# ScalarE's order in the pass of an attention and expert kernel, and the joins of transposed 16-bit planes as one copy each

### What does this kernel compute?

```python
xn = layernorm(x)                                   # x: 2 x 512 x 512, fp32
q, k, v = xn @ wq.T, xn @ wk.T, xn @ wv.T           # 32 query heads, 8 key/value heads, 128 wide
s = q k^T / sqrt(128), causal, within a window of 64
attn = (softmax(s) @ v) @ wo.T
top2 = top_k(xn @ W_gate + b_gate, 2)               # 8 experts
ffn = mean over top2 of relu(xn @ W_e[e] + b_e[e])
out = x + attn + ffn
```

### What was edited?

Each join of two planes is one copy of 1024 values in place of two copies of 512 with a semaphore between them. In step 3 ScalarE copies the query item first, ahead of the exponential. The join of the second expert tile's rows moves from the end of step 2's list to ahead of `p_joined(g, 1)`. The casts of the third expert tile's weights move from the end of step 4 to behind the exponential of step 5.

```diff
@@ rows_joined
                 act.wait_ge(xt_in, g * (16 * MP) + 16 * (c + 1))
-                joined = planes[1][:, :].rearrange("p (a c h) -> p a c h", a=KC, h=2)
-                nc.scalar.copy(joined[:, :, :, 0], xgT_planes[:, 0:KC, :]).then_inc(x_low, 1)
-                act.wait_ge(x_low, g * MP + c + 1)
-                nc.scalar.copy(joined[:, :, :, 1], xgT_planes[:, KC:2 * KC, :]).then_inc(x_joined, 1)
+                nc.scalar.copy(planes[1][:, :].rearrange("p (a c h) -> p a c h", a=KC, h=2),
+                               xgT_planes[:, :, :].rearrange("p (h a) c -> p a c h", h=2)).then_inc(x_joined, 1)
@@ p_joined
-                joined = pT[:, :, :, :].rearrange("p j h q -> p (j h q)").bitcast(u16).rearrange("p (a c h) -> p a c h", a=4, h=2)
-                nc.scalar.copy(joined[:, :, :, 0], pT_planes[b][:, 0:4, :]).then_inc(pt_low, 1)
-                act.wait_ge(pt_low, g * T + u + 1)
-                nc.scalar.copy(joined[:, :, :, 1], pT_planes[b][:, 4:8, :]).then_inc(pt_out, 1)
+                nc.scalar.copy(pT[:, :, :, :].rearrange("p j h q -> p (j h q)").bitcast(u16).rearrange("p (a c h) -> p a c h", a=4, h=2),
+                               pT_planes[b][:, :, :].rearrange("p (h a) c -> p a c h", h=2)).then_inc(pt_out, 1)
@@ a_step
-                ahead = int(s in OUT_AHEAD)
+                ahead = int(s in OUT_AHEAD or s == 3)
...
                     nc.scalar.activation(pr[:, s % 2, :, :], pr[:, s % 2, :, :], ACT.Exp).then_inc(p_exp, 1)
+                if s == 5:
+                    act.wait_ge(y_mm, tile(g, 2))
+                    for name in ("e2a", "e2b"):
+                        hi(name, arrived(g, name, last))
...
                     for name in ("e1a", "e1b"):
                         hi(name, arrived(g, name, last))
+                    rows_joined(g, 1, last)
                     p_joined(g, 1)
-                if tile_at(JOIN_STEP, s, last) is not None:
+                if s > 2 and tile_at(JOIN_STEP, s, last) is not None:
                     rows_joined(g, JOIN_STEP[s], last)
...
-                if s == 4:
-                    act.wait_ge(y_mm, tile(g, 2))
-                    for name in ("e2a", "e2b"):
-                        hi(name, arrived(g, name, last))
```

More of the change, by code:

```diff
@@ L244, in build @@
         pt_mm, pt_out = sem("pt_mm"), sem("pt_out")
-        p_split, pt_low = sem("p_split"), sem("pt_low")
+        p_split = sem("p_split")
         p_turned = [sem("p_turned0"), sem("p_turned1")]
@@ L250, in build @@
         xg_in = [sem("xg_in0"), sem("xg_in1")]
-        xt_in, x_low, x_joined = sem("xt_in"), sem("x_low"), sem("x_joined")
+        xt_in, x_joined = sem("xt_in"), sem("x_joined")
         x_hi, x_kept, x_lo = sem("x_hi"), sem("x_kept"), sem("x_lo")
```

### What does the profiler show before the change?

The page is one execution under the profiler, slowest core; times in us unless marked ns, Lnnn a source line. Parts: engine busy times, 40 slices in busy tenths (PEclk is TensorE's granted clock), DMA queues, the critical chain, the costliest instruction groups (busy, mean ns, idle before and its releaser), DMA issues.

```text
span 660.6 us, 9846 instructions
## 1 busy us (share of the span) xinstructions
PE 644.4 (98%) x3164; PEld 539.3 (82%) x3164; DVE 377.3 (57%) x774; ACT 382.9 (58%) x638; POOL 300.4 (45%) x279
## 2 busy tenths in 40 slices
PE   8999999899999999999999999999999999999997
PEld 8888887688888887788878888788888887788885
DVE  6623168543777267743877278744876286732553
ACT  4661277644775466834774367745774377646752
POOL 3272167420954165621854067423863086424533
PEclk9999999799999999999999999999999999999999
DMA  8554859545795469645885569535985569534444
GB/s 295 200 208 177 224 147 206 128 86 173 167 230 109 115 177 207 158 85 173 199 198 111 134 185 234 123 65 188 233 181 107 169 147 240 109 74 158 101 118 153
DMA packets 129860, 107.23 MB, mean 162 GB/s; under 512 B 88241, under 2 KB 103601, under 8 KB 129841
## 3 DMA queue, kind: packets, MB, share of 16 engines
q1 hardware_dynamic: 124064, 92.58, 52.3%
q0 software_dynamic: 5776, 14.42, 11.0%
HBM read 69.23 MB, written 17.04 MB: 131 GB/s over the span
## 4 chain that ended last, share of the span: by engine, by line
PE 61%; issue 12%; DMA 7%; DVE 7%; ACT 6%; POOL 5%; SPq 2%; POOLq 0%; ACTq 0%; DVEq 0%
PE p_item L1210 21%; PE p_out L1348 11%; PE p_item L1255 6%; DMA stage<-in_we 5%; PE p_out L1354 5%; PE p_o L1365 5%; PE p_scores L1405 3%; PE p_y L1210 3%; DMA pT_planes<-p_planes 2%; POOL w_e_lo L511 2%; PE p_scores L1441 1%; DVE p_planes L1126 1%; ACT pT L767 1%; PE p_item L1271 1%; ACT ring L796 1%
## 5 line engine op out<-in xcount | busy, mean ns | idle before, releaser
L511 POOL TENSOR_TENSOR w_e_lo<-stage,w_e_hi 128x1024 fp32r<-128x1024 f32 x46 | 110.3, 2434 | 158.9 <-ACT w_e_hi L648 158.9
L1210 PE MATMUL p_item<-xT_hi,w_q_hi 128*128 128x512 f32 x256 | 108.0, 422 | 0.0
L1210 PE MATMUL p_item<-xT_hi,w_q_lo 128*128 128x512 f32 x256 | 100.8, 394 | 0.0
L1210 PE MATMUL p_item<-xT_lo,w_q_hi 128*128 128x512 f32 x256 | 100.3, 392 | 0.0
L1348 PE MATMUL p_out<-w_o_hi,oT_hi 128*128 128x512 f32 x252 | 99.2, 394 | 0.2
L1348 PE MATMUL p_out<-w_o_lo,oT_hi 128*128 128x512 f32 x252 | 98.2, 390 | 0.0
L1063 DVE TENSOR_TENSOR acc<-p_out,acc 128x512 f32<-128x512 f32 x63 | 43.2, 686 | 87.5 <-PE p_out L1354 87.5
L1365 PE MATMUL p_o<-pT,v 128*128 128x256 f32 x256 | 67.3, 385 | 5.9 <-ACT pT L769 5.9
L1354 PE MATMUL p_out<-w_o_hi,oT_lo 128*128 128x512 f32 x252 | 67.6, 390 | 0.0
L517 POOL TENSOR_TENSOR carry<-iota_e 128x1 f32<-128x1 f32 x69 | 17.6, 255 | 108.8 <-ACT y L822 61.9
L1405 PEld LDWEIGHTS p_scores<-kT,qT 128*128 128x128 f32 x448 | 59.0, 194 | 8.7 <-issue 5.1
(11 more groups left out here) (202 smaller groups left out, 1315.6 us busy)
## 6 DMA issues: line engine op xcount, KB each, us to landing
stage<-in_we SPq DMA_DIRECT2D x46, 512.0 KB, 4.5
stage<-in_wq SPq DMA_DIRECT2D x16, 512.0 KB, 5.8
stage<-in_wo SPq DMA_DIRECT2D x16, 512.0 KB, 7.7
be_b<-in_be SPq DMA_DIRECT2D x23, 256.0 KB, 3.7
v_rows<-qT SPq DMA_DIRECT2D x16, 256.0 KB, 2.1
v<-v_rows SPq DMA_DIRECT2D x16, 256.0 KB, 3.5
y_rows<-y POOLq DMA_DIRECT2D x3, 768.0 KB, 6.2
acc<-in_x SPq DMA_DIRECT2D x8, 256.0 KB, 9.0
```

Source lines behind the costliest of these rows:

```text
L511: nc.gpsimd.tensor_tensor(lo_ap, staged(name), F(hi_ap), ALU.subtract).then_inc(w_split, 1)
L1210: ins = nc.tensor.matmul(out_ap, a, b, start=(n == 1), stop=(n == 3 * len(terms)))
```

### What were the times without the change?

| | |
|---|---|
| time, median of 3 | 656.6 us (656.39 to 660.66) |
| profiled execution | 662.7 us, span 660.6 us |
| PE busy | 644.4 us (98%) |
| PEld busy | 539.3 us (82%) |
| DVE busy | 377.3 us (57%) |
| ACT busy | 382.9 us (58%) |
| POOL busy | 300.4 us (45%) |
| mean granted clock of TensorE | 0.994 of full speed |

### Did it help?

Faster: a run takes 0.56% less time than it did.

The changed kernel takes 654.6 us (median of 10 runs, 652.73 to 655.95), the kernel before, on the same chip, 656.86 us (10 runs, 656.03 to 660.66). The ratio is 0.9944 with a 95% interval of 0.9921 to 0.9966: faster by about 0.6%, some 3.7 us. The two medians differ by less, 2.3 us; what follows goes by the ratios and their intervals. On another chip the same kernel gave 0.9938 (0.9917 to 0.9959).

The account below looks back on a forecast made before the run. The prediction took TensorE, 98% busy, as the bound. It summed 3.5 us before the scores and 3.9 us before the value product to 7.4, took off a little to 7 us, giving 649.6 us, range 643.5 to 656.5.

Parts of the forecast that it names:

- faster by over 1%: Outcome class for the whole kernel, given a chance of 0.50, against 0.41 for within 1% and 0.09 for slower by over 1%.
- the query copy (3.5 us): TensorE's scores of step 4: with the query copy first in step 3 their wait should be gone, 3.5 us counted in full.
- some 40 us of ScalarE that mostly lie off the path: Single joins on ScalarE: each ending about 0.5 us earlier, 79 times, some 40 us, mostly off the path.
- The 5.9 us before the value product: TensorE's waits before the product of probabilities with v: about two thirds, 3.9 us, counted as gain.
- moving them behind the exponential frees the join by about 2 us: ScalarE, step 5: two casts of the third tile's weights, 1.05 us each, no longer ahead of the join of pT.
- 0.4 us for waits that return on VectorE and elsewhere: A little taken off the 7.4 us sum, giving 7 us, for waits returning on VectorE, the transposes and GpSimd.
- the longest wait, 2.9 us: Longest single wait before the value product: may have a late transpose behind it, so only two thirds of 5.9 us counted.
- VectorE then also gets its exponentials earlier: Side effect of the new ScalarE order on VectorE, stated with no size.
- If the single copy runs like the cast, each join ends about 0.5 us earlier: ScalarE joins: two copies of 781 and 778 ns become one copy like the 1049 ns cast of 1024 values.
- The way to a slower kernel: Single copy reading alternately from two planes costs twice per value: joins over 2 us, 56 just ahead of a product, 665 us.

### Why was the prediction right, and where it was off?

The forecast was 649.6 us, from 643.5 to 656.5; the kernel took 654.6 us. Direction and range held; the outcome that it thought likeliest, faster by over 1%, did not come. Of the gain of 7 us that it summed, about 3.7 us came (0.9944 of 656.86). That the sum came out on the right side was luck as much as reading: it counted 7 us for the order of ScalarE and nothing for the single joins, and the runs show the reverse.

**What caused the outcome.** One copy of 1024 values for each join of two 16-bit planes made the kernel faster, and the new order of ScalarE took part of that away. With the single joins alone the kernel took 652.35 us, 0.9908 of the kernel before (0.9882 to 0.9933); with the order alone 660.57 us, 1.0042 of it (1.0023 to 1.0061). The rest of the order neither helped nor hurt measurably: with all of the change but the moved casts the kernel took 652.24 us. The harmful piece is the move of the two weight casts of the third expert tile behind the exponential of step 5: with everything else as changed and only these casts at the end of step 5 the kernel took 647.31 us, 0.9843 of the kernel before, and the wait of the output product for VectorE's addition to `acc` (4.5 us on the matmuls, 7.5 us on the weight loads, in seven passes) was gone.

**Which waits would go: right; what took them away: wrong in part.** The forecast was that the scores of step 4 would no longer wait for the query copy (3.5 us) nor the value product for the join of pT (5.9 us). Both are absent from the waits after. But with the single joins alone they were 2.8 us together in place of 9.4, and putting the query copy back behind the exponential cost nothing measurable (653.62 us, 0.9927). The joins' "some 40 us of ScalarE that mostly lie off the path" stood at nothing in the sum, although the same text had each of the two waits standing behind a join; alone they brought about 0.9%, some 6 us.

**The 5.9 us before the value product, two thirds counted as gain: the step that failed.** The casts were thought to leave the path when they no longer stood ahead of the join of pT ("moving them behind the exponential frees the join by about 2 us"). It did free it. But behind the exponential they stand ahead of the third tile's row join and high part; VectorE's list has the subtraction that needs this high part ahead of the addition to `acc`; and TensorE's next output product needs that addition. In the pass looked at VectorE was idle 2.17 us for it, against 0.28 us with the casts at the end of the step. With the order alone TensorE's matmuls waited 9.0 us for `acc`, about the 9.4 us of waits that the order had been meant to remove. The text had allowed 0.4 us for waits that return on VectorE and elsewhere.

**What stood behind those 5.9 us: misread.** The prediction put them down to the 2 us that the two casts take, and the longest wait, 2.9 us, perhaps to a late transpose. In the kernel before, the casts themselves had waited for their weights. This is the longest wait, two casts of ScalarE and the value product of TensorE:

```profile
116.02 1.06 ACT L648 CAST w_e_hi<-stage 128x1024 fp32r<-128x1024 f32 x1 [1.92 <-DMA stage<-in_we]
118.14 1.04 ACT L648 CAST w_e_hi<-stage 128x1024 fp32r<-128x1024 f32 x1 [1.06 <-DMA stage<-in_we]
...
120.69 2.08 PE L1365 MATMUL p_o<-pT,v 128*128 128x256 f32 x4 [2.91 <-ACT pT L769]
```

In all five passes in which the value product of step 5 waited (2.91, 0.47, 0.63, 0.81 and 0.70 us) the casts ahead of it had waited for this transfer (2.98, 0.56, 0.54, 0.88 and 0.61 us; the sixth wait of the product, 0.38 us, stood in another step), and in the two passes without a wait of the product the two casts took 2.26 and 2.20 us together, at most 0.3 us over the 2.00 that a pair takes elsewhere. One step later the weights had landed: in the changed kernel the casts waited for nothing. With the single joins alone the casts waited as long as before, 5.8 us in all, but the value product only 1.5 us; a join then takes about 0.4 us less.

The Trainium skill, "TensorE: Matmul & The Clock Gate", section "Step-by-step: what each phase is for", says that TensorE is the only engine that reorders, and only its weight loads. VectorE's rows of the changed kernel agree: its free time of 2.17 us was not filled with the addition, whose operands were ready, TensorE's output product of step 5 having ended some 4 us earlier.

**"VectorE then also gets its exponentials earlier": right, and beside the point.** VectorE's wait for them fell from 51.2 to 33.9 us in total, and its waits for the high parts of the expert tiles' rows rose from 5.5 to 15.5 us.

**"If the single copy runs like the cast, each join ends about 0.5 us earlier": nearly right.** It takes 1175 ns and the cast 1043, so a join of 1559 ns of busy time lost 0.38 us, and a little more from start to end (a pair took 1.60 us, from 250.99 to 252.59), since the second copy of a pair began only after the first had ended. ScalarE's busy time fell by 28.6 us instead of about 40. The Trainium skill, "ScalarE: Activation LUTs", section "What ACT_TABLE_LOAD costs", gives 186 ns and 0.833 ns a value for an instruction with immediate scale and bias, an estimate of 1039 ns for 1024 values; the fp32 casts agree with 1043 ns, and the 16-bit joins lie 136 ns above it.

**The way to a slower kernel: did not happen.** It asked for more than 2 us per join; the copy reads alternately from two planes and takes 1175 ns.

**The rows that the sum rested on were of a slow execution.** The profile of before is of an execution of 662.7 us, above all ten timed runs (656.03 to 660.66). Two things stand out in it. The granted clock was 0.96 in the stretch from 66 to 144 us, and 1.00 in the same stretch after; columns are us, busy us and matmuls of each engine, clock, DMA share, GB/s, before first:

```profile
66.00:144.00 78.00, 73.81 (x357) 61.03 (x356) 43.25 (x88) 45.22 (x68) 38.12 (x37) 0.96 0.70 164
```

```profile
66.00:144.00 78.00, 75.62 (x376) 62.21 (x375) 44.41 (x90) 42.71 (x60) 38.05 (x37) 1.00 0.73 171
```

The loss sits right behind the wait of 2.91 us: from 120.6 to about 126.5 us the granted clock was 0.50 (1.2 GHz), and the four matmuls at 120.69 took 2.08 us where those at 269.85 take 1.13. Six us at half the clock are about 3 us lost, an estimate.

And the wait for the query copy stood in only three of its seven passes; in two of those the join of pT had itself waited 1.63 and 1.38 us for a late DMA transpose. From the key copy of one half of a pass to that of the other, these two passes took 37.8 us, while four passes without the wait took 35.6 to 36.5 us, and four of the changed kernel's take 36.1 us there (two more 36.7 and 36.8). So the pass that was read as typical was one of the worst. The two spans differ by 7.3 us, the forecast's size, and the medians by much less.

### What carries over to other kernels?

When work is moved on an engine that runs its list in order, look not only at who waited for what stood behind it, but at who waits for what it now stands ahead of, and follow that through the next engine's list as well: here the casts met VectorE's subtraction, behind it an addition, behind that TensorE. The consumer of the moved work is the bound for how late it may go; these casts were needed only two steps later, and at the end of the step they caused no wait that the profile shows. When a wait stands behind an instruction, look at whether that instruction waited itself: here the casts did, for a transfer, and at the later place that wait was gone. A wait seen in one pass of a loop should be counted in every pass, and the profiled execution's time compared with the median, before it is multiplied.

### What did the runs show of the hardware?

ScalarE's copy that weaves two 16-bit planes into one row of 1024 values, source values taken in turn from places 1024 bytes apart, ran in 1175 ns, against 1049 ns for an fp32 cast of as many values in the kernel before; two copies of 512 values, each writing every other 16-bit place, took 781 and 778 ns, against 618 to 632 ns for casts of 512 fp32 values that also come from SBUF. Writing every other place cost more than reading in turn from two planes; why was not tried.

TensorE's granted clock was at its lower level (1.2 GHz, 0.50 in the rows) behind two waits of nearly 3 us. In the kernel before it waited 2.91 us until 120.69 us, and from 120.6 to 126.5 us the clock was 0.50; in the changed kernel with the casts back at the end of step 4 it waited 2.83 us until 121.21 us, and from 123.0 to 125 us the clock was 0.50. After the waits of 1.20 us (single joins alone) and 1.26 us (changed kernel) in the same pass it stayed at 1.00.
